# Cross-attention over 1,500 keys: transposes and key and value projections on two 64-row PE tiles, banks in pairs

## The diff under test

The transposed context keeps even columns of D in one plane and odd columns in another, on two blocks of 64 partitions that hold different keys. Transposes read 64 (or 61) rows and write 128 partitions by 64 columns; each 64-row tile accumulates both planes of D for its own keys. A batch has two units of six key tiles in place of three of four. The four job banks become two pairs, and one instruction empties a pair (values: two). The other jobs are spread so that a slot has at most one of them beside an attend, and VectorE's shift work is cut into three pieces in three slots.

```diff
-    UT = 4
-    UN = KT // UT
-    UC = UT * KP
+    UN = 3
+    UC = SK // UN
+    UT = UC // KP
+    KC = SK // 4
+    KH = 64
-    P_BANK = (3, 4, 5, 6)
+    P_PAIR = ((3, 4), (5, 6))
+    P_BANK = P_PAIR[0] + P_PAIR[1]
-    X_AT = (0, 2, 5, 8, 10, 14, 17, 19, 24, 27, 29, 33)
-    AT = {"t0": 4, "k0": 7, "t1": 12, "sum": 13, "k1": 16, "t2": 21, "v0": 22, "inv": 23, "k2": 26,
-          "v1": 31, "q": 32, "v2": 35}
+    X_AT = (0, 2, 4, 6, 8, 10, 12, 13, 15, 17, 18, 20)
+    AT = {"t0": 1, "k0": 3, "t1": 7, "k1": 9, "sum": 11, "v0": 14, "inv": 16, "v1": 19, "q": 21}
+    SLOT = {0: "t0", 1: "k0", 3: "t1", 4: "k1", 7: "v0", 10: "v1"}
+    SUM_SLOT, INV_SLOT, Q_SLOT = 5, 8, 11
...
-        ctx_t = sb("ctx_t", [D, 2, SK])
+        ctx_t = sb("ctx_t", [128, 2, KT // 2, 2, 2 * KH])
...
+            def free_pair(b, at):
 
                 if not isinstance(b.n, int) or before[b.n, at]:
                     pe.wait_ge(emptied[at % NP], earlier(b, at))
-                return P_BANK[at % NP]
+                return P_PAIR[at % NP]
 
             def transpose_ctx(b, b2_, u):
-                for s in range(UT):
-                    last = nc.tensor.transpose(ps[:, bank, KP * s:KP * s + KP],
-                                               ctx_rows[:, b2_.par, UT * u + s], ident[0:KP, 0:KP])
+                banks = free_pair(b, at)
+                pe.sem_inc(pe_gate, 1)
+                for i in range(3):
+                    t = 6 * u + 2 * i
+                    for half in range(2):
+                        for h, (lo, hi) in enumerate(((0, KH), (KH, KP))):
+                            at_col = KH * (2 * i + half)
+                            last = nc.tensor.transpose(ps[:, banks[h], at_col:at_col + hi - lo],
+                                                       ctx_rows[lo:hi, b2_.par].rearrange("p t d -> p (t d)")[
+                                                           :, D * t + half:D * t + 2 * D:2],
+                                                       ident[lo:hi, lo:hi])
 
             def project_k(b, b2_, u):
-                mm(ps[:, bank, 0:UC], wk_sb[:], ctx_t[:, b2_.par, UC * u:UC * u + UC],
-                   start=True, stop=True).then_inc(filled[at % NP], 1)
+                for half in range(2):
+                    for h in range(2):
+                        last = mm(ps[:, banks[h], 0:KC].rearrange("p (t c) -> p t c", c=KP),
+                                  wk_sb[RT * h:RT * h + RT, half],
+                                  ctx_t[RT * h:RT * h + RT, b2_.par, 3 * u:3 * u + 3, half, 0:KP],
+                                  start=(half == 0), stop=(half == 1))
+                last.then_inc(filled[at % NP], 1)
 
             def project_v(b, b1_, u):
-                for s in range(UT):
-                    t = UT * u + s
-                    last = mm(ps[0:KP, bank, D * s:D * s + D], ctx_t[:, b1_.par, KP * t:KP * t + KP], wv_sb[:],
-                              start=True, stop=True)
+                for i in range(3):
+                    for half in range(2):
+                        for h in range(2):
+                            last = mm(ps[0:KP, banks[h], D * i:D * i + D],
+                                      ctx_t[RT * h:RT * h + RT, b1_.par, 3 * u + i, half, 0:KP],
+                                      wv_sb[RT * h:RT * h + RT, half], start=(half == 0), stop=(half == 1))
...
             def score_max(b, s):
+                banks = free_pair(b, at)
                 for j in range(J):
-                    bank = free_bank(b, at + j)
-                    mm(ps[0:PC, bank, 0:UC], ...).then_inc(filled[(at + j) % NP], 1)
+                    last = mm(ps[0:PC, banks[j], 0:UC], ...)
+                last.then_inc(filled[at % NP], 1)
...
             def store_ctx_t(b, b2_, u):
-                copy(ctx_t[:, b2_.par, UC * u:UC * u + UC], ps[:, bank, 0:UC]).then_inc(emptied[at % NP], 1)
+                copy(ctx_t[:, b2_.par, 3 * u:3 * u + 3].rearrange("p i e (h c) -> p h (i e) c", h=2),
+                     ps[:, bank:bank + 2, 0:KT // 2 * KH].rearrange("p h (t c) -> p h t c", c=KH)
+                     ).then_inc(emptied[at % NP], 1)
 
             def store_k(b, b2_, u):
-                nc.scalar.activation(k_full[:, UC * u:UC * u + UC], ps[:, bank, 0:UC],
-                                     ACT.Identity, bias=bk_sb[:]).then_inc(emptied[at % NP], 1)
+                nc.scalar.activation(k_full[:, 2 * KC * u:2 * KC * u + 2 * KC].rearrange("p (i h c) -> p h i c", h=2, c=KP),
+                                     ps[:, bank:bank + 2, 0:KC].rearrange("p h (i c) -> p h i c", c=KP),
+                                     ACT.Identity, bias=bk_sb[:]
+                                     ).then_inc(emptied[at % NP], 1)
...
             def reduce_max(b, s):
-                for j in range(J):
-                    at = X_AT[s] + j
-                    bank = await_bank(b, at)
-                    vec.tensor_reduce(mx[:, bx.par, j, n % G, n // G:n // G + 1], ps[0:PC, bank, 0:UC], AX.X,
-                                      ALU.max).then_inc(emptied[at % NP], 1)
+                at = X_AT[s]
+                bank = await_bank(b, at)
+                vec.tensor_reduce(mx[:, bx.par, :, n % G, n // G], ps[0:PC, bank:bank + 2, 0:UC], AX.X,
+                                  ALU.max).then_inc(emptied[at % NP], 1)
...
             # VectorE's step
+                for s in range(KT):
+                    if has_maxima(b, s):
+                        reduce_max(b, s)
+                    if s == ST - 1 and inside(b, -1):
+                        store_acc(bm)
+                    if s == SUM_SLOT and inside(b, -1):
+                        ...
+                    if s == INV_SLOT and inside(b, 1):
+                        negate_max(b, b1_)
+                    if s == INV_SLOT and inside(b, -1):
+                        bank = await_bank(b, AT["inv"])
+                        pick(bank, emptied[AT["inv"] % NP])
+                    if s == INV_SLOT + 1:
+                        if inside(b, 1):
+                            split_shift(b, b1_)
+                        if inside(b, -1):
+                            dve.wait_ge(emptied[AT["inv"] % NP], earlier(b, AT["inv"]) + 1)
+                            store_attn(bm)
+                    if s == INV_SLOT + 2 and inside(b, 1):
+                        split_rest(b1_)
```

More of the change, by code:

```diff
@@ L70, in xattn_ffn_kernel @@
     S_BANK = (0, 1, 2)
-    P_BANK = (3, 4, 5, 6)
+    P_PAIR = ((3, 4), (5, 6))
+    P_BANK = P_PAIR[0] + P_PAIR[1]
     O_BANK = 7
-    X_AT = (0, 2, 5, 8, 10, 14, 17, 19, 24, 27, 29, 33)
-    AT = {"t0": 4, "k0": 7, "t1": 12, "sum": 13, "k1": 16, "t2": 21, "v0": 22, "inv": 23, "k2": 26,
-          "v1": 31, "q": 32, "v2": 35}
-    T_JOB, K_JOB, V_JOB = (tuple(c + str(u) for u in range(UN)) for c in "tkv")
-    NP = len(P_BANK)
-    A_STEP = 36 // NP
+    X_AT = (0, 2, 4, 6, 8, 10, 12, 13, 15, 17, 18, 20)
+    AT = {"t0": 1, "k0": 3, "t1": 7, "k1": 9, "sum": 11, "v0": 14, "inv": 16, "v1": 19, "q": 21}
+    SLOT = {0: "t0", 1: "k0", 3: "t1", 4: "k1", 7: "v0", 10: "v1"}
+    SUM_SLOT, INV_SLOT, Q_SLOT = 5, 8, 11
+    NP = len(P_PAIR)
+    USED = X_AT + tuple(AT.values())
+    A_STEP = [sum(at % NP == pair for at in USED) for pair in range(NP)]
     def places(n):
@@ L104, in earlier @@
             return before[b.n, at]
-        return A_STEP * b.n + (before[REGULAR, at] - A_STEP * REGULAR)
+        return A_STEP[at % NP] * b.n + (before[REGULAR, at] - A_STEP[at % NP] * REGULAR)
+    filled_before_last = [sum(at % NP == pair for n in range(FIRST_STEP, B - 1) for at in places(n)) for pair in range(NP)]
     for n in range(REGULAR, B - 2):
-        for at in range(A_STEP * NP):
-            assert before[n, at] == A_STEP * n + before[REGULAR, at] - A_STEP * REGULAR
+        for at in USED:
+            assert before[n, at] == before[REGULAR, at] + A_STEP[at % NP] * (n - REGULAR)
     with ExitStack() as es:
@@ L156, in xattn_ffn_kernel @@
         ones_row = sb("ones_row", [1, 128])
-        wk_raw, wq_raw, wk_sb, wv_sb, wq_sb, wo_sb = (
-            sb(n, [D, D]) for n in ("wk_raw", "wq_raw", "wk_sb", "wv_sb", "wq_sb", "wo_sb"))
+        wq_raw, wq_sb, wo_sb = (sb(n, [D, D]) for n in ("wq_raw", "wq_sb", "wo_sb"))
+        wk_raw, wk_sb, wv_sb = (sb(n, [128, 2, D]) for n in ("wk_raw", "wk_sb", "wv_sb"))
         w1_sb = sb("w1_sb", [D, HID])
@@ L242, in load_ctx, with load_halves @@
                     sp.dma_start(ctx_rows[lo:hi, b.par], ctx_dram[b.n, lo:hi]).then_inc(ctx_loaded[b.par], 16)
+            def load_halves(dst, src, signal):
+                for h in range(2):
+                    sp.dma_start(dst[RT * h:RT * h + RT], src.rearrange("(r e) d -> r e d", e=2)).then_inc(signal, 16)
             def load_rest():
-                for dst, src in ((wv_sb, Wv), (wo_sb, Wo), (w1_sb, W1[EXPERT]), (bv_sb, col(bv)),
+                load_halves(wv_sb, Wv, w_loaded)
+                for dst, src in ((wo_sb, Wo), (w1_sb, W1[EXPERT]), (bv_sb, col(bv)),
```

(172 more changed lines are left out.)

55 lines of the change are left out of this document (24 added, 31 removed).

## The computation

```python
x = x + xattn(ctx, ctx, layernorm(x))        # x: 32 x 56 x 128, ctx: 32 x 1500 x 128, 16 heads of 8
x = x + ffn(layernorm(x))                    # one expert: 128 -> 256 -> relu -> 128
def xattn(key, value, query):
    k, v, q = heads(key @ Wk + bk), heads(value @ Wv + bv), heads(query @ Wq + bq)
    attn = softmax(einsum('bhqd,bhkd->bhqk', q, k) / sqrt(8))
    return merge(einsum('bhqk,bhkd->bhqd', attn, v)) @ Wo + bo
```

## Where the time went without the edit

| what | before |
|---|---|
| time, median of 3 runs (range) | 986.57 us (985.52 to 987.05) |
| the profiled execution's own time, its span | 985.72 us, 983.9 us |
| TensorE busy (mean granted clock) | 853.3 us, 87% (0.967) |
| VectorE busy | 644.7 us, 66% |
| ScalarE busy | 564.1 us, 57% |
| GpSimd busy | 290.8 us, 30% |
| TensorE's share of the chain that ended last | 75% |
| VectorE's, ScalarE's | 12%, 6% |

### Its profile

The page is one execution under the profiler, slowest core; times in us unless marked ns, Lnnn a source line. Parts: engine busy times, 40 slices in busy tenths (PEclk is TensorE's granted clock), DMA queues, the critical chain, the costliest instruction groups (busy, mean ns, idle before and its releaser), DMA issues.

```text
span 983.9 us, 31273 instructions
## 1 busy us (share of the span) xinstructions
PE 853.3 (87%) x11888; PEld 615.4 (63%) x11888; DVE 644.7 (66%) x1230; ACT 564.1 (57%) x1116; POOL 290.8 (30%) x408
## 2 busy tenths in 40 slices
PE   2798888988888898888888988888889888888987
PEld 1356666766666666666666666666666666666775
DVE  5476666676676766676667666666766766667644
ACT  1345656565565665655656655656665656556463
POOL 6442323232233232232322232323232333332000
PEclk9879999999999999999999999999999999999799
DMA  5333233333332333333223323232333333322001
GB/s 122 132 130 127 89 109 130 122 103 117 108 108 92 120 128 103 123 98 128 94 97 128 128 97 128 98 124 81 115 128 114 112 109 117 107 85 95 33 3 38
DMA packets 57967, 103.83 MB, mean 106 GB/s; under 512 B 9522, under 2 KB 53940, under 8 KB 57940
## 3 DMA queue, kind: packets, MB, share of 16 engines
q1 hardware_dynamic: 51492, 100.69, 30.2%
q0 software_dynamic: 6144, 2.76, 1.2%
q10 hardware_dynamic: 304, 0.00, 0.0%
HBM read 26.02 MB, written 0.92 MB: 27 GB/s over the span
## 4 chain that ended last, share of the span: by engine, by line
PE 75%; DVE 12%; ACT 6%; issue 5%; ACTq 1%; DMA 1%; DVEq 0%
PE ps L448 20%; PE ps L465 18%; PE ps L412 10%; PE ps L404 7%; DVE mx L810 7%; PE ps L426 7%; PE ps L396 6%; ACT probs L616 5%; DVE shift L825 2%; PE ps L479 1%; PE ps L473 1%; PE ps L437 1%; PE ps L433 1%; DMA bk_sb<-in_L_xattn_bk_dram 1%; PE ps L560 1%
## 5 line engine op out<-in xcount | busy, mean ns | idle before, releaser
L810 DVE TENSOR_REDUCE mx<-ps 112x1 f32<-112x500 f32 x768 | 481.5, 671 | 237.7 <-PE ps L426 229.4
L616 ACT ACTIVATE probs<-ps 125x448 f32<-125x448 f32 x768 | 375.1, 540 | 248.1 <-PE ps L448 246.3
L448 PEld LDWEIGHTS ps<-q_pack,k_pack 64*125 64x125 f32 x3072 | 197.6, 185 | 192.1 <-ACT probs L616 164.1
L448 PE MATMUL ps<-q_pack,k_pack 64*125 64x112 f32 x3072 | 248.9, 281 | 57.5 <-ACT probs L616 57.3
L336 POOL CAST k_hi<-k_full 128x500 fp32r<-128x500 f32 x96 | 57.6, 600 | 503.6 <-ACT k_full L642 503.6
L465 PE MATMUL ps<-probs,v_ext 125*32 125x112 f32 (+1 forms) x6144 | 183.4, 270 | 1.1 <-ACT probs L616 1.1
L426 PE MATMUL ps<-k_pack,q_diag 64*112 64x500 f32 x768 | 172.5, 442 | 2.5 <-DVE mx L810 1.9
L465 PEld LDWEIGHTS ps<-probs,v_ext 125*32 125x32 f32 (+1 forms) x6144 | 149.5, 108 | 14.6 <-ACT probs L616 6.0
L412 PE MATMUL ps<-wv_sb,ctx_t 128*125 128x128 f32 x768 | 110.3, 288 | 43.4 <-DVE mx L810 43.4
L412 PEld LDWEIGHTS ps<-wv_sb,ctx_t 128*125 128x125 f32 x768 | 94.3, 193 | 60.7 <-DVE mx L810 53.2
L338 POOL TENSOR_TENSOR k_lo<-k_full,k_hi 128x500 fp32r<-128x500 f32 x96 | 121.1, 1261 | 7.7
(11 more groups left out here) (81 smaller groups left out, 358.4 us busy)
## 6 DMA issues: line engine op xcount, KB each, us to landing
k_pack<-k_hi SPq DMA_DIRECT2D x192, 250.0 KB, 2.4
k_pack<-k_lo SPq DMA_DIRECT2D x96, 250.0 KB, 2.5
ctx_rows<-in_ctx_dram SPq DMA_DIRECT2D x32, 672.0 KB
ctx_rows<-in_ctx_dram SPq DMA_DIRECT2D x32, 78.0 KB
q_diag<-q_hi POOLq DMA_DIRECT2D x128, 14.0 KB, 1.6
q_diag<-q_lo POOLq DMA_DIRECT2D x64, 14.0 KB, 1.6
x_sb<-in_x_dram SPq DMA_DIRECT2D x1, 896.0 KB, 6.3
out_dram<-xn SPq DMA_DIRECT2D x3, 256.0 KB, 2.3
```

What stands on the lines that cost most here:

```text
L448: last = mm(ps[0:KP, S_BANK[(2 * t + j) % 3], PC * g:PC * g + PC], k_pack[RT * j:RT * j + RT, b.par, g, KP * t:KP * t + KP], q_pack[RT * j ...
L616: nc.scalar.activation(probs[0:KP, 2 * (t % RING) + j], ps[0:KP, S_BANK[n % 3], 0:HALF], ACT.Exp, scale=SCALE).then_inc(exped, 1)
L810: vec.tensor_reduce(mx[:, bx.par, j, n % G, n // G:n // G + 1], ps[0:PC, bank, 0:UC], AX.X, ALU.max).then_inc(emptied[at % NP], 1)
```

## A guess before measuring

TensorE was taken as busy for most of a 27.84 us step. Terms -0.3 - 0.86 + 0.4 + 0.3 gave about -0.45 us per step, times 32 -14 us: 972 us predicted, range 945 to 1,000.

## Timing with the edit

The kernel now needs 8.0% more time.

The changed kernel took 1,063.74 us (median of 4, 1,061.57 to 1,068.54) against 986.05 us for the kernel before in the same runs: 1.0798 times as long, interval 1.0756 to 1.0839. The prediction was 972 us, range 945 to 1,000. A few executions of a kernel run about 7% longer at a lower granted clock (one of 13 of the kernel before took 1,054.33 us, at 0.891 instead of some 0.97), and the ratios leave these out.

What follows compares the result with a forecast made beforehand.

Steps and rivals of the forecast that it cites:

- The strongest way to the other side: Weight loads not hidden behind short matmuls, bank pairs serialising TensorE with VectorE: +0.5 us per step, 1,003 us; chance of slower 0.28.
- About -0.45 us per step, -14 us: Predicted net change of one batch's step on TensorE, and the same times 32 for the whole kernel.
- As many columns per row tile as before: Key and value jobs on TensorE stream the same columns per row tile, so the split itself gives little.
- 0.3 us of 1.5: Transposes on TensorE: 1.5 us for twelve full ones before, of which an estimated 0.3 us goes per step.
- Two of the four 0.43 us waits go: TensorE idles ahead of scores when the slot before held no other job; two such waits vanish, 0.86 us per step.
- the 1.42 us wait for VectorE comes back in other places: A value job's wait for its bank reappears as about 0.8 us before the last maxima and 0.6 before the shift.
- new waits add 0.7 us: Per step on TensorE: 0.4 us for key jobs awaiting the transposed copy, 0.3 us for single maxima.
- Ahead of the last maxima: VectorE's casts stand before these maxima and TensorE must wait for the whole reduction: about 0.8 us.
- ahead of the shift: TensorE's wait for VectorE in the last two slots, before the shift: about 0.6 us.
- transposed copy: Key jobs on TensorE wait for a longer copy of the transposed context, about 0.2 us twice per step.
- the 0.1 us of the prediction: TensorE's wait for single maxima, 0.1 us two or three times per step.
- One reduction over two banks at 1.2 us: On VectorE one reduction of 1,000 columns replaces two of 0.67 us and takes an estimated 1.2 us.

## Looking back

### Why the prediction was wrong

**Main cause.** TensorE's program is a loop of 14 passes, two batches' steps in each, and the change made TensorE wait for the loop's own code whenever it jumped back. It added instructions to that loop. The transposes went from 12 to 24 matmuls per batch, and the value and key projections from 12 and 3 float32 matmuls to 24 and 8. The loop grew from 1,553 to 1,752 instructions and moved some 330 instructions further into the program, so that by the count of its instructions it lay across eight 16 KB blocks of code instead of seven. It was then no longer kept between passes: 138 packets of code were fetched in the run, where the kernel before fetched 19. At each of the 13 returns TensorE waited some 4 and 3 us for code and then ran about 4 us at a granted clock of 0.50, half its speed. With nothing changed but the loop's place, 32 instructions later, the kernel took 954.56 us instead of 1,063.74: 109 us, or 8.4 us per return (109 / 13). Conversely, the kernel before with its loop moved 80 instructions later took 1,048.66 us at the least (median of four 1,065.87) instead of 984.57. That the place of the loop's code sets this cost is shown by these two. That eight blocks against seven is what matters in the place is an inference: both loops that were fetched again also began close to a block's end.

**"The strongest way to the other side": wrong mechanism, far too small.** The prediction named weight loads that don't hide and pairs of banks that serialise TensorE with VectorE, 0.5 us per step, 1,003 us. Neither costs that: a step away from the loop's return took 26.59 us against 27.84. The step that failed is that the sum had no term for the loop's code: more instructions per step were put at nothing, without a reason, and they cost 109 us. That the change doubled the matmuls of these jobs could be read from the diff. What the profile of before showed was a code queue silent from 180 to 900 us, that is, a loop that stayed loaded; its length, 1,553 instructions, could be counted there as well, but not how long a loop may be and stay.

**"About -0.45 us per step, -14 us": right direction, too small.** Without the code waits, in the changed kernel with its loop moved, a step at the full clock gives back 1.25 us and the kernel 30 us (954.56 against 984.57). The two don't follow from each other by 32 steps alone. Over the 13 passes from first to last return the mean step took 28.27 us before and 26.58 in the moved kernel, 44 us less in all, of which 11 us come from the clock, a term that the prediction didn't have. In 7 of those passes of the kernel before the granted clock fell to its lower level for a while, with TensorE busy 89% of the pass, and they took 57.1 to 57.3 us instead of 55.7 to 55.8. Windows of the kernel before with and without such a fall:

```profile
220.00:280.00 60.00, 53.62 (x764) 39.31 (x768) 40.40 (x75) 36.37 (x73) 18.73 (x26) 0.97 0.31 105
280.00:340.00 60.00, 53.27 (x804) 38.30 (x802) 40.69 (x77) 36.28 (x74) 17.43 (x25) 1.00 0.34 118
```

In the moved kernel the clock stayed at its upper level from 86 to 874 us. Against that, the parts ahead of the first return and behind the last got 12 us longer by the change (2.8 and 9.2 us).

The pieces of the step follow. Start to start, in the kernel with the loop moved:

```profile
313.76 0.81 PE L422 MATMUL ps<-ident,ctx_rows 64*128 64x64 f32 x12
314.39 0.62 PE L483 MATMUL ps<-q_pack,k_pack 64*125 64x112 f32 x8
315.22 0.48 PE L461 MATMUL ps<-k_pack,q_diag 64*112 64x500 f32 x2 [0.21 <-DVE mx L848]
315.58 1.50 PE L434 MATMUL ps<-ctx_t,wk_sb 64*128 64x375 f32 x7
...
317.29 0.47 PE L461 MATMUL ps<-k_pack,q_diag 64*112 64x500 f32 x2
...
324.13 0.56 PE L508 MATMUL ps<-sum_sel,acc_sb 128*112 128x4 f32 x4 [0.41 <-ACT k_full L679]
...
328.39 1.58 PE L446 MATMUL ps<-wv_sb,ctx_t 64*125 64x128 f32 x24 [0.22 <-DVE mx L848]
329.73 0.63 PE L483 MATMUL ps<-q_pack,k_pack 64*125 64x112 f32 x8
...
331.01 0.69 PE L514 MATMUL ps<-ident,inv_mask 112*128 112x112 f32 x4 [0.39 <-ACT v_ext L664]
```

A key job and two value jobs of the kernel before, each with what follows it:

```profile
309.86 1.11 PE L404 MATMUL ps<-ctx_t,wk_sb 128*128 128x500 f32 x2
310.90 0.64 PE L448 MATMUL ps<-q_pack,k_pack 64*125 64x112 f32 x8
...
314.58 1.14 PE L412 MATMUL ps<-wv_sb,ctx_t 128*125 128x128 f32 x8 [1.42 <-DVE mx L810]
315.48 0.45 PE L433 MATMUL ps<-q_diag,ident_r 128*128 128x448 f32 x1
...
318.20 1.14 PE L412 MATMUL ps<-wv_sb,ctx_t 128*125 128x128 f32 x8
319.27 0.65 PE L448 MATMUL ps<-q_pack,k_pack 64*125 64x112 f32 x8
```

- *"As many columns per row tile as before", hence nothing from keys and values: wrong.* The columns are as many, but they went faster. A key job and the eight scores behind it took 317.29 - 315.58 = 1.71 us; less 0.48 us for the scores, 1.23 us for 750 keys. Before, a job of 500 keys took 1.04 us. Per step that is 2 x 1.23 = 2.46 against 3 x 1.04 = 3.12 us, 0.66 us less. A value job took 1.34 us for six tiles, 2.68 us per step, where three jobs of four tiles took about 2.84 (0.87, 0.90 and 1.07, start to start), 0.16 us less.
- *"0.3 us of 1.5" saved on the transposes: right.* Twelve of them took 314.39 - 313.76 = 0.63 us, 1.26 us per step, against 1.55 (0.49, 0.58 and 0.48).
- *Two of the four 0.43 us waits go, the 1.42 us wait for VectorE comes back in other places, new waits add 0.7 us: the net nearly right, the pieces not.* The jobs above account for 1.11 of the 1.25 us (0.66 + 0.16 + 0.29), which leaves 0.14 us for the waits; the prediction had a net 0.16 (0.86 - 0.7). Two slots still wait 0.43 us for ScalarE. Ahead of the last maxima TensorE lost about 0.3 us and not 0.8, and ahead of the shift nothing and not 0.6, so the 1.42 us did go. In its place came waits that the prediction didn't have: 0.41 us ahead of the sums until ScalarE had emptied a pair of key banks, 0.39 us ahead of the inverse until it had emptied values, and 0.22 us ahead of a value job for VectorE. The key jobs did not wait for their transposed copy, where the prediction had 0.2 us twice. Ahead of the maxima after a transpose the 0.1 us of the prediction was 0.21 us idle, twice.
- *One reduction over two banks at 1.2 us: right*, 1,199 ns.

The gain of a step at the full clock was thus underrated by 0.8 us, the largest part of it in the key jobs. Together with the clock and the longer ends this made the moved kernel 17 us faster than the forecast (954.56 against 972), still inside the range; that it is no further off is in part luck, as the gain of the clock and the loss at the ends, both unforeseen, nearly cancel. What took the time out of the range was a cost of 109 us that went away when the loop's code was moved and nothing else was changed.

### What to carry to other kernels

When a change adds instructions to a hardware loop, count the loop's instructions and the 16 KB blocks that they touch, first and last ones included, and look at the instruction queue in the profile. In the runs here seven blocks stayed and eight did not, though a start close to a block's end was never tested apart from the count. Packets that keep coming in the steady state, and "issue" waits spaced by one pass, mean that the loop is fetched anew each time. Moving the loop by a few dozen instructions, or writing it out on that one engine, tells in one run whether a slowdown is the change or its code; here moving it by 32 instructions turned 8% slower into 3% faster. A slowdown that sits in one place per pass should be priced apart from the steady step before the change is judged.

### What the runs showed of the hardware that was not expected

- A loop of 1,553 instructions that touched seven blocks ran with no instruction packet between 180 and 900 us; moved by 80 instructions, so that by the count 10 of them fell into an eighth block, it was fetched again at 7 of 13 returns in the profiled run, with waits of 2.3 to 3.4 us in pairs. The loop of 1,752 instructions was fetched anew at every return when it touched eight blocks (waits of 3.8 to 4.0 and 2.3 to 3.2 us) and at none when it touched seven. The branch back lasted 4.1 to 4.4 us at each return in the first case and 0.21 to 0.25 us in the second.
- Code read straight on is nearly free: 106 packets, 1.74 MB over 949 us, with no wait of TensorE for "issue" over 1.0 us in the steady part.
- A pause costs twice: over 9 us with 1.94 us of work the granted clock fell, and it was 0.50 for the 4 us of work behind the waits.
- The clock can also fall in steady work: in 7 of 13 passes of the kernel before, with TensorE busy 89% of the pass, each 1.5 us longer for it. In the changed kernel with its loop moved, busy 91%, it did not fall between 86 and 874 us. What makes the difference no run separates.
- Float32 key jobs on two 64-row tiles at once took 1.23 us for 375 columns and both halves of D on each tile; on all 128 rows 500 columns took 1.04 us. A float32 matmul shows as two records, so per column and pass (1,500 and 1,000 of them) that is 0.82 against 1.04 ns. Which property of the tiles does it, no run here separates.
